# Two steps of VectorE swapped in the edge-mask loop of a two-layer gated graph network

## The chip, the cores and the metric

The kernel runs on one core of a Trainium2 chip. The metric is the device time of one execution in microseconds (us). The engines are named as the profile names them: PE is TensorE's matmul and PEld its weight load, DVE is VectorE, ACT is ScalarE, POOL is GpSimd, SP is SyncE, which here only issues DMAs.

## The reference

18,750 nodes with 64 features each, and 318,750 edges (source, destination, one noise value). With `h = relu(layernorm(x))`, the result is `x + h + x1 + x2`, where `x1` and `x2` come from two layers of this form (`row`, `col` are the ends of an edge):

```python
h1 = jax.nn.relu(f1 @ nbW + nbb)          # f1 = x[row]
h2 = jax.nn.relu(f2 @ selfW + selfb)      # f2 = x[col]
log_alpha = jnp.concatenate([h1, h2], axis=1) @ attW + attb
gate = jax.nn.sigmoid(jnp.log(u) - jnp.log1p(-u) + log_alpha)
mask = jnp.clip(gate * (ZETA - GAMMA) + GAMMA, 0.0, 1.0)[:, 0]
rowsum = jax.ops.segment_sum(mask, row, num_segments=N_NODES) + EPS_DEG
d_inv_sqrt = jnp.clip(rowsum ** (-0.5), 0.0, 10.0)
vals = mask * d_inv_sqrt[row] * d_inv_sqrt[col]
return jax.ops.segment_sum(vals[:, None] * f2, row, num_segments=N_NODES)
```

So each edge needs two node scores gathered, a mask computed from them, and the mask added up by row.

## The kernel before

The kernel first sorts the edges into groups (to about 1,850 us). Then each of two layers has four stages: the node scores (matmuls over all nodes), **the edge-mask loop**, the weighted messages of the edges, and their sum by row. The change is in the edge-mask loop alone, which runs from about 1,830 to 2,555 us in the first layer and from about 4,214 to 4,940 us in the second. The kernel also has a general path for other inputs (the `Else` branches), which is not taken here.

The mask loop works on T = 156 tiles of 2,048 edges (128 lanes by 16), two tiles at a time: TP = 78 pairs in each layer. Two sets of buffers alternate by `v` = 0, 1. The loop body of every engine holds two pairs; the first two pairs and the last two are written out in front of the loop and behind it (`steps`). Each engine runs its own program in order, and semaphores join them. For pair p the work is:

- SP (`load_local`, L431 to L439) loads the row positions (`rlo_d`, two tiles), the column positions (`crel_d`, two tiles), each spread to all 128 partitions, and two small tables (`b_window`). Each buffer has one copy per tile of a pair, so a load for pair p waits until the one-hot matrix of pair p - 1 has been made from the same buffer.
- DVE, `hots` (L1116, L1118): three one-hot matrices from these loads, each 128x2048. They are made two pairs ahead: the iteration of pair p makes those of p + 2. ACT, `odd_hot` (L743, L745): the fourth of them, also two pairs ahead.
- PE, `gather_local` (L1516, L1521): picks the scores with these one-hots, one pair ahead.
- DVE, `h_hots` (L1121): the one-hot of the row's high part, one pair ahead. `choose` (L1127, L1132): multiplies and sums, which gives the logits of pair p.
- ACT, `gates` (L757, L759): sigmoid and scaling of these logits. POOL, `split_masks` (L558 to L565): six small instructions on 128x32 elements that clip the mask, keep it, and split it into three bf16 parts. The last one raises `mask_split`.
- DVE, `lo_hots` (L1138): two one-hots of the row's low part. DVE, `weigh_rows` (L1145): waits for `mask_split` of pair p - 1 and multiplies its three mask parts into the high one-hots, two instructions of 128x1152. PE, `add_rows` (L1531): adds them into the row sums.

On DVE the iteration of pair p is therefore: `hots(p + 2)`, `weigh_rows(p - 1)`, `choose(p)`, `lo_hots(p)`, `h_hots(p + 1)`. The wait inside `weigh_rows` is the only one of DVE on POOL:

Of the kernel before, what the change touches and what calls it, by code (L numbers as in the profile page):

```python
# [58 lines left out]
def build(nc, x, src, dst, noise, params, out):  # L59
# [21 lines left out]
    with ctx:  # L81
# [220 lines left out]
        def wait(eng, semaphore, value):  # L302

            if not isinstance(value, int) or value > 0:
                eng.wait_ge(semaphore, value)
# [543 lines left out]
        def _(dve):  # L849
# [224 lines left out]
            for L in range(2):  # L1074
# [37 lines left out]
                def hots(p_, v):  # L1112
                    for u in range(2):
                        dve.wait_ge(lo_loaded[u], (L * TP + p_ + 1) * 16)
                        wait(dve, gathered[0], L * T + p_ * 2 + u - 3)
                        dve.tensor_scalar(q_hot[L][:, v, u, :], q_bc[:, u, :], pid[:, 0:1], None, ALU.is_equal).then_inc(one_hot_ready[0], 1)  # L1116
                    dve.wait_ge(crel_loaded[0], (L * TP + p_ + 1) * 16)
                    dve.tensor_scalar(col_hot[:, v, 0, :], crel_bc[:, 0, :], pid[:, 0:1], None, ALU.is_equal).then_inc(one_hot_ready[1], 1)  # L1118

                def h_hots(p_, v):  # L1120
                    dve.tensor_tensor(h_hot[:, v, :, :, :], hwin[:, :, :].unsqueeze(1).to_broadcast([P, 2, HW, CT]),  # L1121
                                      hb[:, bass.ds(p_ * 2 * CT, 2 * CT)].rearrange("p (u j) -> p u j", u=2).unsqueeze(2).to_broadcast([P, 2, HW, CT]), ALU.is_equal).then_inc(hi_one_hot_ready, 1)

                def choose(p_, v):
                    dve.wait_ge(gathered[0], L * T + p_ * 2 + 2)
                    dve.wait_ge(hi_one_hot_ready, L * TP + p_ + 1)
                    dve.tensor_tensor(chosen[:, v, :, 0:HW].rearrange("p (u j) n -> p u j n", u=2), psG[:, 2 * v:2 * v + 2, 0:CT * HW].rearrange("p u (j n) -> p u j n", n=HW),  # L1127
                                      h_hot[:, v, :, :, :].rearrange("p u n j -> p u j n"), ALU.mult).then_inc(selected[0], 1)
                    dve.wait_ge(selected[0], L * TP + p_ + 1)
                    dve.wait_ge(extras_ready, L * TP + p_ + 1)  # L1130
                    wait(dve, mask_ready, L * TP + p_ - 1)
                    dve.tensor_reduce(gate[:, v, :], chosen[:, v, :, :], AX.X, ALU.add).then_inc(logits_ready, 1)  # L1132

                def lo_hots(p_, v):
                    for u in range(2):
                        t = p_ * 2 + u
                        wait(dve, sums_added, L * T + t - 3)
                        dve.tensor_tensor(lo_hot[L][:, v, u, :, :], iota16[:, :, :],  # L1138
                                          lof[:, bass.ds(t * CT, CT)].unsqueeze(1).to_broadcast([P, P, CT]), ALU.is_equal).then_inc(lo_one_hot_ready, 1)

                def weigh_rows(p_, v):
                    dve.wait_ge(mask_split, L * TP + p_ + 1)
                    for u in range(2):
                        wait(dve, sums_added, L * T + p_ * 2 + u - 3)
                        dve.tensor_tensor(weighted[v][:, u, :, :, :], h_hot[:, v, u, :, :].unsqueeze(1).to_broadcast([P, 3, HW, CT]),  # L1145
                                          mask_parts[:, :, v, u * CT:(u + 1) * CT].unsqueeze(2).to_broadcast([P, 3, HW, CT]), ALU.mult).then_inc(weighted_ready, 1)

                def local_masks(i):
                    for v in range(2):
                        p_ = i * 2 + v  # L1150
                        if not isinstance(i, int) or p_ + 2 < TP:
                            hots(p_ + 2, v)
                        if not isinstance(i, int) or p_ > 0:
                            weigh_rows(p_ - 1, 1 - v)
                        choose(p_, v)
                        lo_hots(p_, v)
                        if not isinstance(i, int) or p_ + 1 < TP:
                            h_hots(p_ + 1, 1 - v)
# [26 lines left out]
                with dve.If(is_local):  # L1185
                    for v in range(2):
                        hots(v, v)
                    h_hots(0, 0)
                    local_masks(0)
                    steps(dve, 1, T // 4, local_masks)  # L1190
                    weigh_rows(TP - 1, 1)
                    dve.wait_ge(row_sums_ready, L + 1)
                    dve.tensor_reduce(abr[:, 0, :], psR[:, 1, 0:3 * HI].rearrange("p (m h) -> p h m", m=3), AX.X, ALU.add).then_inc(row_sums_kept, 1)
# [444 lines left out]
```

## Time and profile before

| quantity | value |
|---|---|
| time, three runs | 6453.6, 6455.86, 6460.83 us; median 6455.86 |
| the profiled execution's own time | 6455.86 us |
| its span, first to last instruction | 6454.1 us |
| DVE busy over the span | 5279.6 us (82%) |
| PE busy, PEld busy | 4433.2 us (69%), 3992.8 us (62%) |
| ACT, POOL busy | 2500.7 us (39%), 1241.8 us (19%) |
| mean granted clock of TensorE | 0.682 of full |

The profile shows one execution. Shares over the whole span mix stages with different limits. The span cut in 40 equal slices (161 us each) shows the stages: each digit is the busy share in tenths.

```profile
PE   3777777775878887355556767978885455557766
DVE  8999999996459998899976666079998999966666
POOL 0000000000013333000025444023332000035444
PEclk9777777775555555677778898555555667778888
```

The mask loops are the two stretches where POOL shows 3 and DVE 9 (slices 12 to 15 and 27 to 30, counted from 1 as 13 to 16 and 28 to 31).

### The profile page before, as it was taken

To read this page: it belongs to the slowest core of one execution; us is meant where nothing else is said; L and a number is where in the kernel's file an instruction comes from. 1 tells how busy PE (TensorE), PEld (TensorE's weight loads), DVE (VectorE), ACT (ScalarE), POOL (GpSimd) and SP (SyncE) were. 2 spreads that over 40 slices of the span, in tenths; PEclk is the share of its full clock that TensorE was granted. 3 is DMA by queue.
4 is the path that set the end of the run, shared out by engine and by line. 5 is a ranking of instruction groups with operands and counts; after the bars stand their busy time and mean duration, and the time that the engine had idled before them with its cause. 6 is when DMAs were issued, how large, how long until landed. Compare 5 with 4: busy or idle time off the path is not lost. (4 is left out here: it accounts for less than half of the span.)

```text
span 6454.1 us, 166440 instructions
## 1 busy us (share of the span) xinstructions
PE 4433.2 (69%) x58388; PEld 3992.8 (62%) x58388; DVE 5279.6 (82%) x10519; ACT 2500.7 (39%) x5126; POOL 1241.8 (19%) x1562
## 2 busy tenths in 40 slices
PE   3777777775878887355556767978885455557766
PEld 2666666664468887344446666578885354446666
DVE  8999999996459998899976666079998999966666
ACT  2666666662345554355520000445553455510000
POOL 0000000000013333000025444023332000035444
PEclk9777777775555555677778898555555667778888
DMA  2000000000456665799979988066665899979998
GB/s 67 0 0 0 0 0 0 0 0 9 12 190 232 233 234 169 260 333 333 332 245 250 248 245 233 0 216 231 232 233 161 286 332 331 333 232 252 250 251 227
DMA packets 438061, 1160.68 MB, mean 180 GB/s; under 512 B 211241, under 2 KB 216974, under 8 KB 437402
## 3 DMA queue, kind: packets, MB, share of 16 engines
q1 hardware_dynamic: 316671, 549.99, 27.3%
q0 software_dynamic: 75264, 354.33, 20.1%
q10 hardware_dynamic: 46036, 255.30, 10.4%
q8 instruction: 40, 0.66, 0.0%
q14 instruction: 50, 0.41, 0.0%
HBM read 936.26 MB, written 281.94 MB: 189 GB/s over the span
## 5 line engine op out<-in xcount | busy, mean ns | idle before, releaser
L1585 PE MATMUL psG<-y_window,area 128*128 128x64 bf16 x14976 | 678.2, 218 | 769.7 <-DVE area L1233 612.3
L1585 PEld LDWEIGHTS psG<-y_window,area 128*128 128x128 bf16 x14976 | 634.2, 115 | 814.0 <-issue 500.9
L1598 PE MATMUL psG<-work,edge 112*128 112x192 bf16 x7104 | 770.2, 277 | 393.2 <-DVE edge L1268 392.8
L1598 PEld LDWEIGHTS psG<-work,edge 112*128 112x128 bf16 x7104 | 726.7, 150 | 436.0 <-DVE edge L1268 350.2
L580 POOL DMA_INDIRECT work<-msg_d,widx x444 | 543.7, 1225 | 2063.6 <-issue 1633.9
L636 ACT ACTIVATE work<-iota,work 128x149 bf16<-128x149 f32 x2496 | 788.9, 406 | 0.0
L1407 PE MATMUL psG<-area,work 128*128 128x112 bf16 x2496 | 551.3, 390 | 337.7 <-DVE area L965 337.7
L1407 PEld LDWEIGHTS psG<-area,work 128*128 128x128 bf16 x2496 | 357.7, 149 | 486.3 <-issue 342.3
L1400 PE MATMUL psG<-work,merge 128*128 128x148 bf16 x4992 | 544.4, 293 | 69.8 <-ACT work L636 69.8
L1400 PEld LDWEIGHTS psG<-work,merge 128*128 128x128 bf16 x4992 | 527.7, 132 | 92.2 <-issue 66.3
L1268 DVE TENSOR_TENSOR edge<-y_edge,ids 112x2048 bf16<-112x2048 int16 x444 | 524.8, 1223 | 23.1
L810 ACT ACTIVATE work<-merge 128x1024 bf16<-128x1024 f32 x312 | 329.7, 1057 | 549.1 <-DVE merge L1243 549.1
L743 ACT ACTIVATE edge<-merge,npid 128x2048 bf16<-128x2048 uint16 x156 | 312.4, 2003 | 475.6 <-DMA merge<-crel_d 469.4
L805 ACT ACTIVATE work<-merge 128x1024 bf16<-128x1024 f32 x312 | 329.8, 1057 | 197.8 <-issue 93.1
L951 DVE SCALAR_TENSOR_TENSOR work<-merge,work,psG 128x148 bf16<-128x148 f32 x1248 | 367.6, 366 | 39.1 <-ACT work L627 39.1
L951 DVE SCALAR_TENSOR_TENSOR area<-merge,work,psG 128x148 bf16<-128x148 f32 x1248 | 367.6, 366 | 25.1 <-DVE work L946 18.2
L1247 DVE TENSOR_TENSOR work<-merge,work 128x1024 bf16<-128x1024 f32 x312 | 382.4, 1226 | 2.2 <-ACT work L810 2.2
L1238 DVE TENSOR_TENSOR merge<-psG,edge 128x1024 f32<-128x1024 f32 x312 | 380.1, 1218 | 2.6 <-PE psG L1585 2.6
L1243 DVE TENSOR_TENSOR merge<-merge,work 128x1024 f32<-128x1024 f32 x312 | 380.3, 1219 | 1.0 <-ACT work L805 1.0
L1263 DVE TENSOR_TENSOR ids<-work,shift 112x32 int16<-112x32 int16 x222 | 47.4, 214 | 363.4 <-DMA work<-msg_d,widx 363.4
L1598 PE MATMUL psG<-area,merge 112*128 112x192 bf16 x2304 | 250.0, 277 | 108.6 <-DVE merge L1268 108.6
L558 POOL TENSOR_SCALAR area<-area 128x32 f32<-128x32 f32 x156 | 64.1, 411 | 1315.4 <-ACT area L759 1315.4
(254 smaller groups left out, 8330.7 us busy)
## 6 DMA issues: line engine op xcount, KB each, us to landing
msg_d<-work ACTq DMA_DIRECT2D x312, 784.0 KB, 4.6
area<-rlo_d SPq DMA_DIRECT2D x312, 512.0 KB, 4.2
merge<-crel_d SPq DMA_DIRECT2D x312, 512.0 KB, 5.0
area<-crelp_d SPq DMA_DIRECT2D x312, 512.0 KB, 5.7
y_window<-y_d SPq DMA_DIRECT2D x312, 48.0 KB, 3.7
work<-msg_d,widx POOLq DMA_INDIRECT x444, 10.0
y_d<-cur SPq DMA_DIRECT2D x7, 1008.0 KB, 3.8
y_d<-work SPq DMA_DIRECT2D x7, 1008.0 KB, 4.8
```

Source lines behind the costliest of these rows:

```text
L580: pool.indirect_dma_start(out=windows[par][0:WP, g, :, :].rearrange("p s w -> p (s w)"), out_offset=None, in_=msg_d, in_offset=bass.Indire ...
L636: ins = act.activation(below[:, h, k, :], iota_all[:, :], ACT.Sign, bias=keyf[:, bass.ds(t * CT + k, 1)], scale=-1.0)
L805: act.activation(staged[:, u, :, 0:D], scaled[:, u % 2, :, :], ACT.Copy).then_inc(first_part, 1)
L951: ins = dve.scalar_tensor_tensor(picks[h][:, k, :], iota_half, keyf[:, bass.ds(t * CT + k, 1)], psG[:, h, 0:HB], ALU.is_equal, ALU.mult, a ...
L1238: dve.tensor_tensor(scaled[:, h, :, :], psG[:, 2 * h:2 * h + 2, :].rearrange("p a (j d) -> p (a j) d", d=D), ga[:, bass.ds(t * CT, CT)].un ...
L1243: dve.tensor_tensor(scaled[:, u % 2, :, :], scaled[:, u % 2, :, :], staged[:, u, :, 0:D], ALU.subtract).then_inc(rest_ready, 1)
L1247: dve.tensor_tensor(staged[:, u, :, 2 * D:MW], scaled[:, u % 2, :, :], staged[:, u, :, D:2 * D], ALU.subtract).then_inc(third_part, 1)
L1268: dve.tensor_tensor(q_one_hots[s][0:WP, g, :, :], iota_rows[0:WP, :, :], ids[0:WP, s, g * WIN:(g + 1) * WIN].unsqueeze(1).to_broadcast([WP ...
L1400: ins = pe.matmul(psG[:, h, 0:HB], sides[:, s, :], below[:, h, k, s:s + HB], start=s == 0 and k == 0, stop=s == 1 and k == CT - 1)
L1407: ins = pe.matmul(psG[:, 2 + h, 0:RECS * CT], place[:, h, :, k], spread_rec[:, h, :, :, k], start=k == 0, stop=k == CT - 1)
L1585: ins = pe.matmul(psG[:, 2 * h + k // CH, k % CH * D:(k % CH + 1) * D], col_one_hots[:, h, k * P:(k + 1) * P], y_window[:, h, m * D:(m + 1 ...
L1598: ins = pe.matmul(psG[:, slot_, 0:MW], q_one_hots[slot_][0:WP, g, :, s], windows[slot_][0:WP, g, s, 0:MW], start=g == 0 and s == 0, stop=g ...
```

## The change

In every iteration of DVE's mask loop, `weigh_rows` of the pair before now stands ahead of `hots` of the pair after next. Nothing is added or removed; PE, ACT, POOL and SP keep their programs.

```diff
                 def local_masks(i):
                     for v in range(2):
                         p_ = i * 2 + v
+                        if not isinstance(i, int) or p_ > 0:
+                            weigh_rows(p_ - 1, 1 - v)
                         if not isinstance(i, int) or p_ + 2 < TP:
                             hots(p_ + 2, v)
-                        if not isinstance(i, int) or p_ > 0:
-                            weigh_rows(p_ - 1, 1 - v)
                         choose(p_, v)
                         lo_hots(p_, v)
                         if not isinstance(i, int) or p_ + 1 < TP:
                             h_hots(p_ + 1, 1 - v)
```

DVE's program in front of the loop of the first layer, as a difference (+ is the changed kernel). `area<-area` and `edge<-area` of L1145 are the two buffers of `weigh_rows`; L1116 and L1118 are `hots`.

```order
 L1138 TENSOR_TENSOR cur<-iota,edge 128x2048 x2
 L1121 TENSOR_TENSOR area<-hwin,edge 128x768
+L1145 TENSOR_TENSOR area<-area 128x1152 x2
 L1116 TENSOR_SCALAR cur<-area,pid 128x2048 x2
 L1118 TENSOR_SCALAR edge<-merge,pid 128x2048
-L1145 TENSOR_TENSOR area<-area 128x1152 x2
 L1127 TENSOR_TENSOR edge<-psG,area 128x32x24
 L1132 TENSOR_REDUCE area<-edge 128x32
```

The two instructions of L1145 now follow L1121 at once, and the three of `hots` stand between them and L1127.

Inside the loop, second pair of the body, with what each instruction waits for. Before:

```order
L1121 TENSOR_TENSOR area<-hwin,edge 128x768
L1114 ISA
L305 ISA [waits lo_loaded0]
L1116 TENSOR_SCALAR cur<-area,pid 128x2048 [waits gathered_r]
L305 REGISTER_ALU [waits lo_loaded1]
L1116 TENSOR_SCALAR cur<-area,pid 128x2048 [waits gathered_r]
L1118 TENSOR_SCALAR edge<-merge,pid 128x2048 [waits crel_loaded0]
L1145 TENSOR_TENSOR area<-area 128x1152 [waits sums_added,mask_split]
L1145 TENSOR_TENSOR area<-area 128x1152 [waits sums_added]
```

The same place in the changed kernel:

```order
L1121 TENSOR_TENSOR area<-hwin,edge 128x768
L1145 TENSOR_TENSOR area<-area 128x1152 [waits sums_added,mask_split]
L1145 TENSOR_TENSOR area<-area 128x1152 [waits sums_added]
L1114 ISA
L305 ISA [waits lo_loaded0]
L1116 TENSOR_SCALAR cur<-area,pid 128x2048 [waits gathered_r]
L305 REGISTER_ALU [waits lo_loaded1]
L1116 TENSOR_SCALAR cur<-area,pid 128x2048 [waits gathered_r]
L1118 TENSOR_SCALAR edge<-merge,pid 128x2048 [waits crel_loaded0]
```

The instruction that waits for `mask_split` has moved ahead of the two L1116 and the L1118, which now queue behind that wait.

The head of the loop body in the changed kernel, its first pair:

```order
L310 UNCONDITIONAL_BRANCH
L310 ISA
L305 ISA [waits mask_split]
L1145 TENSOR_TENSOR edge<-area 128x1152 [waits sums_added]
L305 REGISTER_ALU
L1145 TENSOR_TENSOR edge<-area 128x1152 [waits sums_added]
L1114 ISA
L305 ISA [waits lo_loaded0]
L1116 TENSOR_SCALAR cur<-area,pid 128x2048 [waits gathered_r]
```

Here the wait for `mask_split` is an instruction of its own ahead of L1145, as it was before the change; it now comes first in the body instead of behind `hots`.

## Rows read from the trace of the kernel before

**Rows 1.** Mask loops: us, then busy of PE, PEld, DVE, ACT, POOL, clock, DMA share.
```profile
1862.44:2530.30 667.86, 591.99 (x11840) 587.43 (x11840) 650.97 (x740) 363.41 (x445) 245.66 (x444) 0.50 0.69 232
4244.20:4914.45 670.25, 591.94 (x11840) 587.39 (x11840) 650.68 (x740) 363.39 (x445) 245.03 (x444) 0.50 0.69 231
```
**Rows 2.** Timeline, one pair inside the loop: start us, length, engine, line, tiles [idle before].
```profile
2055.28 1.09 DVE L1132 TENSOR_REDUCE area<-edge 128x32 f32<-128x896 f32 x1
...
2057.24 0.41 POOL L558 TENSOR_SCALAR area<-area 128x32 f32<-128x32 f32 x1 [5.11 <-ACT area L759]
2057.86 0.85 POOL L559 COPY edge<-area 128x32 f32 x1 [0.22 <-POOL area L558]
2058.57 0.56 DVE L1121 TENSOR_TENSOR area<-hwin,edge 128x768 bf16<-128x768 bf16 x1
2058.66 0.53 POOL L562 CAST area<-area 128x32 bf16<-128x32 f32 x1
2059.05 1.40 DVE L1116 TENSOR_SCALAR cur<-area,pid 128x2048 bf16<-128x2048 uint16 x2
...
2060.37 0.74 DVE L1118 TENSOR_SCALAR edge<-merge,pid 128x2048 bf16<-128x2048 uint16 x1
...
2060.67 0.55 POOL L565 TENSOR_TENSOR area<-area 128x32 bf16<-128x32 f32 x1
...
2061.25 1.43 DVE L1145 TENSOR_TENSOR area<-area 128x1152 bf16<-128x1152 bf16 x2
...
2062.59 1.62 DVE L1127 TENSOR_TENSOR edge<-psG,area 128x768 f32<-128x768 f32 x1
...
2064.24 1.09 DVE L1132 TENSOR_REDUCE area<-edge 128x32 f32<-128x896 f32 x1
```
**Rows 3.** Timeline of the next pair, the first of the loop body: POOL's last and L1145.
```profile
2069.63 0.55 POOL L565 TENSOR_TENSOR area<-area 128x32 bf16<-128x32 f32 x1
...
2070.33 1.43 DVE L1145 TENSOR_TENSOR edge<-area 128x1152 bf16<-128x1152 bf16 x2 [0.25 <-POOL area L565]
```
**Rows 4.** Timeline behind the loop, where no `hots` is left to make.
```profile
2530.30 1.43 DVE L1145 TENSOR_TENSOR area<-area 128x1152 bf16<-128x1152 bf16 x2
...
2536.59 0.56 DVE L1121 TENSOR_TENSOR area<-hwin,edge 128x768 bf16<-128x768 bf16 x1
2536.68 0.54 POOL L562 CAST area<-area 128x32 bf16<-128x32 f32 x1
...
2537.36 0.24 POOL L563 TENSOR_TENSOR area<-area 128x32 f32<-128x32 f32 x1 [0.15 <-POOL area L562]
...
2538.09 0.24 POOL L565 TENSOR_TENSOR area<-area 128x32 bf16<-128x32 f32 x1
2538.36 1.43 DVE L1145 TENSOR_TENSOR edge<-area 128x1152 bf16<-128x1152 bf16 x2 [1.22 <-POOL area L565]
...
2546.41 1.43 DVE L1145 TENSOR_TENSOR area<-area 128x1152 bf16<-128x1152 bf16 x2 [1.22 <-POOL area L565]
```
**Rows 5.** Line L1145 in the first layer: min/median/max ns, first and last start.
```profile
L1145 DVE TENSOR_TENSOR area<-area x78: 751/756/760, 1862.4 to 2547.1; 128x1152 bf16<-128x1152 bf16 x78
```
**Rows 6.** Timeline: SP's loads of column tiles (L437), and ACT's work behind them.
```profile
2055.21 0.33 SPq L437 DMA_DIRECT2D merge<-crel_d  x1
...
2060.51 2.00 ACT L743 ACTIVATE edge<-merge,npid 128x2048 bf16<-128x2048 uint16 x1 [3.14 <-DMA merge<-crel_d]
...
2061.14 0.33 SPq L437 DMA_DIRECT2D merge<-crel_d  x1
...
2062.55 1.92 ACT L745 ACTIVATE edge<-edge 128x2048 bf16<-128x2048 bf16 x1
...
2064.49 0.33 SPq L437 DMA_DIRECT2D merge<-crel_d  x1
...
2065.36 0.32 ACT L757 ACTIVATE area<-area,attb 128x32 f32<-128x32 f32 x1 [0.90 <-DVE area L1132]
```
**Rows 7.** DMA issues from 1875 to 2525 us: KB each, median us to landing.
```profile
merge<-crel_d SPq DMA_DIRECT2D x144, 512.0 KB, 5.0
```

## The prediction, on record before the changed kernel was run

> **What bounds the kernel now.** I read the page's slices first: the change touches only the two stretches in which DVE shows 9 and POOL 3. Then the busy time by stretch [rows 1]: in the first layer's loop DVE is busy 650.97 of 667.86 us (97%), PE 592 (89%), ACT 363, POOL 246, and the granted clock is 0.50, TensorE's lower level, throughout. That looks like a loop bounded by DVE's work. The timeline says a little more. Follow one pair [rows 2]: the logits are ready when L1132 ends at 2056.37 (2055.28 + 1.09). ACT turns them into gates, POOL starts at 2057.24 and its last instruction, L565, ends at 2061.22. L1145 starts at 2061.25, 0.03 later. DVE's own previous instruction, L1118, had ended at 2061.11. So L1145 starts by POOL's clock already, and so it does in the next pair, where L565 ends at 2070.18, L1145 starts at 2070.33 and the trace marks 0.25 us of idle DVE before it, released by POOL [rows 3].
>
> That makes a ring: L1132 ends, then ACT and POOL, 4.88 us (2061.25 - 2056.37), then L1145, L1127 and L1132 in a row, which end at 2065.33, 4.08 us after L1145's start. The sum, 8.96, is the distance of this pair; with the 0.15 hand-over instead of 0.03 the other pair of the body has about 9.08. The mean over the loop: 667.86 us from the first L1145 of the layer to the one at 2530.30, 74 distances, is 9.025 us [rows 1, 4]. DVE does `lo_hots`, `h_hots` and `hots` during the 4.88 us in which the ring is away from it. Ring and DVE work are equally long almost to the tenth: DVE has work for 650.97 / 74 = 8.8 us a pair, and the ring takes 9.0.
>
> **The change, part by part.** It removes and adds no instruction. It moves `hots` from the shadow of POOL's chain into the ring, behind L1145 and ahead of L1127, L1132. Three terms follow.
>
> 1. *What enters the ring.* Two L1116 and one L1118. From starts: 2059.05 to 2060.37 is 1.32 for the two L1116, though they take 1.40: the next instruction starts 0.08 before the end. L1118 takes 0.74, less 0.08. That is 1.32 + 0.66 = 1.98 us for each pair [rows 2]. The waits of `hots` (`lo_loaded`, `crel_loaded`, `gathered`) cost nothing, see ACT and SP below.
>
> 2. *What leaves it.* POOL's chain becomes shorter, because the last three of its six instructions (L563, L564, L565) ran beside `hots`. In the loop L565 takes 0.55 us [rows 2]. Behind the loop, where there is no `hots` beside the same POOL instructions, L563 and L565 take 0.24 each, L565 ends at 2538.33, and L1145 starts 0.03 later, after 1.22 us in which DVE stood idle [rows 4]. The section "Who interferes with whom" of the Trainium skill's page "SBUF — State Buffer" says why: VectorE and GpSimd share a pair of SBUF ports, and whoever holds it makes the other wait until its instruction is done. By that rule the chain must shorten once `hots` stands elsewhere, and the trace agrees (0.24 against 0.55). Without it the ring would keep its 4.88 to 5.00 us; that is rival A.
>
> 3. *The new distance.* The stretch behind the loop is the new order with `hots` left out: L1121, idle, L1145, L1127, L1132, L1138, L1121. Its distance, 2530.30 to 2538.36, is 8.06, and the next, to 2546.41, is 8.05 [rows 4]. In it DVE is idle 1.22. With `hots` put between L1145 and L1127 the distance is 8.05 + 1.98 = 10.03. One correction: in the first pair of the loop body a separate wait instruction stands ahead of L1145 in both orders, and there L1145 followed L565 by 0.15 instead of 0.03 [rows 2, 3]. Half of the pairs pay this 0.12, mean 0.06. New distance 10.09, against 9.025.
>
> *The count.* Each layer has 77 distances from the first L1145 to the last pair's. Before: 74 of 9.025 and three without `hots` (8.06, 8.05 and one shorter). After: iteration 1 to 75 has `hots` behind its L1145, so 75 distances of 10.09 and the last two as they are. Difference per layer: 75 x 10.09 - 667.86 - 8.06 = 756.8 - 675.9 = 80.8 us. The first L1145 (1862.4 [rows 5]) waits for POOL in both orders and does not move. The second layer's stretch is 670.25 us, one irregularity of about 2.4 us longer [rows 1], which I keep. Two layers: +162 us.
>
> *What is not late.* ACT's `odd_hot` has its own ring: the load issued at 2055.21, L743 at 2060.51, L745 until 2064.47, then the next load at 2064.49: 9.28 us here, 8.96 with the median landing of 5.0 [rows 6, 7]. It is nearly as tight as the other, but 10.09 clears it. SP, however, issues that load in order behind loads that wait for `hots`, and `hots` now comes later against the gates. With L1145 at 0, the two L1116 start at 1.34 and L1118 ends at 3.4. In the trace SP issues the even column load right behind L1118's end (2061.14) and the odd one 3.35 us later, where it waited for L745 [rows 6]; so 3.35 is the most that SP needs. Then the odd load goes out at 6.8 at the latest, L743 starts 5.3 later, L745 ends at 16.0. The gates that queue behind it on ACT are those of two pairs on: their L1132 ends at 10.09 + 1.34 + 1.98 + 1.65 + 1.09 = 16.15. It just fits even so, and by an estimate that SP is free some 1 us sooner the slack is that of before, 0.90 [rows 6], or more. PE adds the rows of a pair right behind L1145 and gathers; it has 592 / 74 = 8.0 us of work [rows 1] in now 10.09. `hots` also queues behind the wait for `mask_split` now; who waits for `hots` is PE's gather, which is about a pair ahead of its use, and SP's loads, just covered.
>
> *Bounds.* Not shown by any row is a `hots` directly behind L1145. From below: L562, which still takes 0.54 beside L1121 [rows 4], shrinks to 0.24 as the others did, if the phases drift so that it meets no DVE instruction: 0.3 less, 9.8. From above: the register instructions between the two L1116, which the sequencer could work off early before but now meets only after the long wait, may become visible, some 0.1 each as the 0.12 above, for three of them 0.3 more, 10.4. I take 10.09, because the stretch behind the loop shows all but 1.98 of it. 0.3 us for each of 150 distances is 45 us.
>
> The sum is made against the profiled execution's own time, 6455.86 us, which is the median of the three runs as well: 6455.86 + 162 = 6618, so 6618 us, +2.5%.
>
> **The rivals.**
>
> *A, POOL's chain stays as long.* If 0.24 behind the loop had another cause (the code written out there, or DMA silence), the ring would be 4.94 + 1.34 + 1.98 + 1.65 + 1.09 = 11.0 us, +1.98 for 150 distances, +297: 6753 us. For it: that stretch moves almost no data. Against: the POOL instructions of the distance 2530.30 to 2538.36 are still those of the loop body, and L562 beside L1121 takes 0.54 in both places [rows 2, 4].
>
> *B, ACT's column one-hots become the bound.* The odd column load lands too late for the gates behind it. For it: ACT idles 3.14 us for that load already [rows 6]. The price: the path spans two pairs, so each 1 us beyond the slack adds 0.5 us a pair, 75 us over 150; with 1 us, 6693 us. Against: a median of 5.0 [rows 7] and a lower load on the DMA engines, as the same bytes are spread over 12% more time.
>
> *C, not slower.* The wait at L1145 nearly vanishes, because with `hots` gone POOL's chain ends by the time L1121 ends. DVE's own work then decides: with L1145 directly behind L1121 a pair takes 10.09 - 1.28 = 8.81 us, 0.21 less than before, 32 us in 150, 6424 us. The point from which it is not slower: L1132's end to L565's end within about 2.9 us, where it is 4.85 in the loop; behind it, with L1121 again 2.20 behind L1132's end, it is 2.20 + 1.74 = 3.94. Against: POOL starts 0.87 after L1132 and L558, L559 and L562 alone bring it to 2.8, beside `lo_hots` and `h_hots`, which do not move; then three instructions of some 0.24 and the gaps between them follow [rows 2, 4].
>
> **How the numbers follow.** Forecast (ring with a short POOL chain, 9.8 to 10.4 a pair) 0.86; A 0.05; B 0.05; C 0.04, of which a quarter lies within 0.2%. What this kernel's measurement can tell from no change is about 0.2%, 13 us. Faster 0.03, same 0.01, slower 0.96. The forecast's own range is 6575 to 6665; it leaves out most of the rivals, 0.14 together. The drift of L562 has little for it, so the range given is 6585 to 6665.
>
> **What would show it.** In the changed profile L1145 has idle time of about 1.2 us before each of its pairs, released by POOL L565 (before, 0.25 in every second one [rows 3]); L563, L564 and L565 have medians near 0.24, L562 stays near 0.53, L559 near 0.85; distances of L1145 are 10.0 to 10.2; L1116 follows L1145 with no idle time; ACT still waits for L1132 before L757; the granted clock of the stretch stays 0.50. DVE's busy time is unchanged within a few us. The forecast is wrong if L563 and L565 still take 0.5, if L743's wait for the load is gone while L757 waits for nothing, or if any stage outside the two loops moves by more than 10 us.

## The result and the profile after

| | before | changed |
|---|---|---|
| median of the runs timed together | 6458.34 us (6453.60 to 6468.73, 4 runs) | 6641.65 us (6623.27 to 6645.11, 4 runs) |
| the profiled execution | 6455.86 us, span 6454.1 | 6641.64 us, span 6639.7 |

The ratio on record is 1.0275, 95% interval [1.0252, 1.0299] (the two medians alone would give 1.0284): slower by 2.7%. The forecast was 6618 us (+2.5%), range 6585 to 6665.

The page of the changed kernel, the slices of the span (166 us each):

```profile
PE   3777777774967777355557667967777255547776
DVE  8999999995378888999966665078888899976666
POOL 0000000000012222000034454012222000024544
PEclk6777777775555555677778887555555677778888
```

In the mask loops DVE shows 8 where it showed 9, and POOL 2 where it showed 3. DVE has become idle, and POOL does the same work in less time. The stretches between the first L1145 and the one behind the last `hots`, with 75 distances in each (columns as in rows 1):

```profile
1861.19:2619.08 757.89, 599.80 (x12000) 595.11 (x12000) 658.04 (x751) 367.18 (x450) 181.34 (x450) 0.50 0.62 205
4349.14:5109.86 760.72, 600.02 (x12000) 595.33 (x12000) 658.06 (x750) 367.69 (x450) 180.03 (x450) 0.50 0.61 204
```

757.89 / 75 is 10.105 us a pair in the first layer, 760.72 / 75 is 10.143 in the second; before it was 9.025 and 9.057 [rows 1]. DVE's work is unchanged, 658.04 / 75 = 8.8 us a pair. One pair in the loop, the answer to rows 2 and 3:

```profile
2049.68 2.36 DVE L1138 TENSOR_TENSOR cur<-iota,edge 128x2048 bf16<-128x2048 bf16 x2
...
2050.63 0.41 POOL L558 TENSOR_SCALAR area<-area 128x32 f32<-128x32 f32 x1 [6.94 <-ACT area L759]
...
2051.26 0.85 POOL L559 COPY edge<-area 128x32 f32 x1 [0.22 <-POOL area L558]
2051.96 0.56 DVE L1121 TENSOR_TENSOR area<-hwin,edge 128x768 bf16<-128x768 bf16 x1
2052.05 0.54 POOL L562 CAST area<-area 128x32 bf16<-128x32 f32 x1
2052.74 0.24 POOL L563 TENSOR_TENSOR area<-area 128x32 f32<-128x32 f32 x1 [0.15 <-POOL area L562]
2053.12 0.21 POOL L564 CAST area<-area 128x32 bf16<-128x32 f32 x1
2053.47 0.24 POOL L565 TENSOR_TENSOR area<-area 128x32 bf16<-128x32 f32 x1
2053.86 1.43 DVE L1145 TENSOR_TENSOR edge<-area 128x1152 bf16<-128x1152 bf16 x2 [1.34 <-POOL area L565]
...
2055.21 1.41 DVE L1116 TENSOR_SCALAR cur<-area,pid 128x2048 bf16<-128x2048 uint16 x2
...
2056.53 0.74 DVE L1118 TENSOR_SCALAR edge<-merge,pid 128x2048 bf16<-128x2048 uint16 x1
2057.20 1.58 DVE L1127 TENSOR_TENSOR edge<-psG,area 128x768 f32<-128x768 f32 x1
...
2063.89 1.43 DVE L1145 TENSOR_TENSOR area<-area 128x1152 bf16<-128x1152 bf16 x2 [1.23 <-POOL area L565]
```

DVE has nothing to do from the end of L1121 (2052.52) to 2053.86, released by POOL. L563 and L565 take 0.24 us instead of some 0.54, L562 beside L1121 still takes 0.54. From L1145 to L1127 are now 3.34 us (2053.86 to 2057.20), where they were 1.34 [rows 2]: `hots` put 2.0 us into the ring. Over the loop of the first layer POOL's last instructions read, first in the kernel before (busy us, mean ns of one, idle before):

```profile
L565 POOL TENSOR_TENSOR area<-area 128x32 bf16<-128x32 f32 x75 | 40.5, 540 | 10.9
L563 POOL TENSOR_TENSOR area<-area 128x32 f32<-128x32 f32 x74 | 40.2, 544 | 11.2 <-POOL area L562 10.3
```

and in the changed kernel:

```profile
L562 POOL CAST area<-area 128x32 bf16<-128x32 f32 x75 | 38.5, 513 | 0.0
...
L563 POOL TENSOR_TENSOR area<-area 128x32 f32<-128x32 f32 x75 | 18.3, 244 | 11.3 <-POOL area L562 8.8
L565 POOL TENSOR_TENSOR area<-area 128x32 bf16<-128x32 f32 x75 | 18.1, 241 | 10.9
```

The loops from the first L1145's start to the last one's grew from 692.4 to 774.3 us and from 694.8 to 777.2 us, together by 164.3 us. The span grew by 185.6. So 21 us lie outside the changed loops, which the swap alone does not explain; the first experiments are about them.

### The profile page after: what moved, and what is told of

The parts are those of the page before. It is cut to its first block and busy times, and to the rows that moved or that the text cites. A ratio compares the mean times of both kernels' runs of the same rounds, so it can differ in the third digit from the quotient of the medians.

```text
span 6639.7 us, 166476 instructions
## 1 busy us (share of the span) xinstructions
PE 4464.0 (67%) x58388; PEld 4020.8 (61%) x58388; DVE 5275.7 (79%) x10519; ACT 2499.6 (38%) x5126; POOL 1104.2 (17%) x1562
## 3 DMA queue, kind: packets, MB, share of 16 engines
q0 software_dynamic: 75264, 354.33, 19.8%
## 5 line engine op out<-in xcount | busy, mean ns | idle before, releaser
L1598 PE MATMUL psG<-work,edge 112*128 112x192 bf16 x7104 | 796.2, 283 | 386.6 <-DVE edge L1268 385.4
L1598 PEld LDWEIGHTS psG<-work,edge 112*128 112x128 bf16 x7104 | 751.4, 151 | 430.5 <-DVE edge L1268 352.3
L558 POOL TENSOR_SCALAR area<-area 128x32 f32<-128x32 f32 x156 | 68.4, 438 | 1620.0 <-ACT area L759 1620.0
```

Source lines behind the costliest of these rows:

```text
L1598: ins = pe.matmul(psG[:, slot_, 0:MW], q_one_hots[slot_][0:WP, g, :, s], windows[slot_][0:WP, g, s, 0:MW], start=g == 0 and s == 0, stop=g ...
```

## The experiments

The edits are shown against the kernel before, and where it is said so against the changed one. "Both loops" is the sum, over the two layers, of the time from the first L1145 to the last in the run's own profile (1387.2 us before, 1551.5 changed); the expectations count to the first L1145 of the last pair, 1.4 us less in both kernels (1385.8 and 1550.1). It is the finer measure, since the whole program scatters by more than the four first runs of before showed: in the three later groups the same kernel ran from 6459.36 to 6500.56, 6450.40 to 6486.12 and 6463.71 to 6502.26 us. Each ratio is to the kernel before as timed in the same group. Distances "a pair" are those of the first layer; the second layer's are up to 0.1 us longer.

| run | median us | ratio to before, 95% interval | both loops us |
|---|---|---|---|
| changed kernel again | 6642.94 | 1.0258 [1.0235, 1.0281] | 1549.7 |
| swap in the first layer only | 6552.88 | 1.0118 [1.0094, 1.0143] | 1468.7 |
| swap in the second layer only | 6549.44 | 1.0108 [1.0087, 1.0128] | 1468.6 |
| old order, POOL's copy last | 6427.10 | 0.9929 [0.9908, 0.9950] | 1348.9 |
| one one-hot behind `weigh_rows` | 6564.29 | 1.0143 [1.0115, 1.0171] | 1476.8 |
| two one-hots behind | 6580.14 | 1.0158 [1.0121, 1.0194] | 1496.2 |
| new order, POOL's copy last | 6573.82 | 1.0164 [1.0135, 1.0193] | 1499.3 |
| new order, `h_hots` behind too | 6655.60 | 1.0291 [1.0261, 1.0322] | 1576.4 |
| one behind, row loads first | 6517.78 | 1.0063 [1.0047, 1.0080] | 1433.2 |
| kernel before again | 6470.56 | 0.9985 [0.9971, 1.0000] | 1387.2 |

**1. The changed kernel again.** No edit.

> The changed kernel once more, for a second profile and more times. The two mask loops together took 1550.1 us in its first profile against 1385.8 before, +164.3; the rest of the program took 21 us more than before, nearly all in the sum by row of the first layer (737.4 against 717.6 us) and the node scores behind it (177.0 against 171.4). Theory S (the rest is a scatter of the granted clock from execution to execution): loops again +164 within 2, but this stage anywhere between 715 and 740 us, so a total between 6620 and 6645. Theory C (the longer loop systematically leaves TensorE with a lower clock behind it): the stage is again near 737 us and the total near 6640.

Both loops 1549.7 us, +162.5. The sum by row of the first layer took 719.6 us this time, not 737, in a total of 6625.03 for that execution. Timed in the same group, the medians of the two kernels differ by 164.1 us (6642.94 and 6478.84), as much as the loops alone. The scatter of theory S is there, theory C's repeated 737 is not.

**2 and 3. The swap in one layer.**

```diff
-                        if not isinstance(i, int) or p_ > 0:
+                        if L == 0 and (not isinstance(i, int) or p_ > 0):
                             weigh_rows(p_ - 1, 1 - v)
                         if not isinstance(i, int) or p_ + 2 < TP:
                             hots(p_ + 2, v)
+                        if L != 0 and (not isinstance(i, int) or p_ > 0):
+                            weigh_rows(p_ - 1, 1 - v)
```

(against the changed kernel; the second run has 1 in place of 0)

> The swap in the first layer's loop alone. Ring theory: 75 distances of 10.1 instead of 9.03 in one loop: +82 us, 6540. If the first layer's longer loop is what lowers the clock behind it (theory C), the sum by row and the node scores of the first layer take 24 us more as well: 6564, and the other run with the second layer alone does not show them. Theory S: +82 with a scatter of some 20 that does not go with the layer.

> The swap in the second layer's loop alone. Ring theory: +82 us, 6540. Theory C: exactly +82, since everything up to the second loop is as before, and what is behind the second loop was no longer in the changed kernel (1514 against 1516 us). Theory S: +82, with the same scatter as the run with the first layer alone.

Each gives half: the loop with the swap takes 773.3 (first layer) or 776.7 us (second), the other one stays at 695.4 or 691.9. By the ratios they cost 1.18% and 1.08% of some 6479 us, 76 and 70 us, each with about 15 us of uncertainty, so 82 is inside. The sum by row of the first layer and the node scores behind it (they belong to the second layer) took 719.8 and 177.1 us where the loop ahead of them was lengthened, and 727.2 and 175.6 where it was not. That is the wrong way round for theory C.

The stages outside the loops in the profiles, with TensorE's granted clock in the sum by row:

| profile | sum by row, layer 1 | its clock | node scores behind it | sum by row, layer 2 |
|---|---|---|---|---|
| before | 717.6 | 0.87 | 171.4 | 729.6 |
| before again | 725.2 | 0.84 | 178.6 | 730.6 |
| changed | 737.4 | 0.83 | 177.0 | 728.5 |
| changed again | 719.6 | 0.85 | 178.5 | 729.3 |
| first layer only | 719.8 | 0.84 | 177.1 | 736.7 |
| second layer only | 727.2 | 0.86 | 175.6 | 739.2 |
| POOL's copy last | 722.0 | 0.86 | 179.0 | 727.2 |
| one behind | 736.2 | 0.85 | 178.8 | 733.7 |
| two behind | 735.1 | 0.85 | 174.9 | 731.4 |
| new order, copy last | 717.7 | 0.85 | 174.9 | 728.5 |
| `h_hots` behind too | 720.4 | 0.85 | 175.1 | 740.4 |
| one behind, loads first | 731.5 | 0.85 | 175.4 | 727.3 |

The sum by row lies anywhere from 717.6 to 737.4 us in the first layer and 727.2 to 740.4 in the second, with no order by length of the mask loop. The first profile of before happened to have the lowest sum by row of the first layer and the lowest node scores behind it, the first profile of the changed kernel the highest sum. The span less both loops is 5,067 and 5,081 us in the two profiles of before, 5,088 and 5,073 in the two of the changed kernel, and 5,065 to 5,096 over all twelve. What makes an execution long or short there is not settled, and theory S's granted clock is not shown to be the cause: it goes with the time only loosely (0.85 in 717.7 and in 736.2).

**4. The old order with POOL's copy last.**

```diff
+                        wait(pool, mask_ready, L * TP + p_)
                         pool.wait_ge(gate_ready, (L * TP + p_) * 2 + 2)
                         pool.nop(nofuse=True)
                         step(1, pool.tensor_scalar(mask_now[:, :], gate[:, v, :], 1.0, None, ALU.min))
-                        pool.tensor_copy(ga[:, cols], mask_now[:, :]).then_inc(mask_ready, 1)
...
                         pool.tensor_tensor(mask_parts[:, 2, v, :], mask_rest, mask_parts[:, 1, v, :], ALU.subtract).then_inc(mask_split, 1)
+                        pool.tensor_copy(ga[:, cols], mask_now[:, :]).then_inc(mask_ready, 1)
```

> The kernel before, DVE's order untouched, but POOL's copy of the mask (0.85 us in the loop) comes behind the instruction that raises mask_split instead of second of six. Ring theory: the old order is bound by POOL's chain by a narrow margin, and the chain now ends before L1118 does. Then DVE's own work decides, 8.8 us a pair instead of 9.04: -36 us, 6420; or, if ACT's ring through the column load (8.96 to 9.28 us in one pair of the trace) takes over, about -10 us, 6447. If DVE's work and not POOL's chain bounded the loop before: no change, within 5 us. POOL's wait for its own earlier copy is expected to cost nothing.

(The added wait keeps POOL's first instruction from overwriting the mask before the copy has read it.) Both loops 1348.9 us, -38.3, 8.79 us a pair in the first layer; the ratio is 0.9929. So the loop before was bound by POOL's chain, and with some slack there DVE's own work decides. DVE's waits for POOL from 1900 to 2500 us (us in total, times, longest), before and in this run:

```profile
DVE edge L1145 <- POOL area L565: 7.9, 32, 0.3
DVE edge L1146 <- POOL area L565: 0.5, 2, 0.2
```

The wait for `mask_split` is not DVE's only one on POOL, as the description of the kernel has it: `choose` waits for `mask_ready`, which the moved copy raises, before its reduction. That one asks for the copy of two pairs back, and in the first layer the reduction follows its multiply by the same 0.03 us before and in this run, so it costs nothing here. Busy time from 1900 to 2500 us in this run (columns as in rows 1):

```profile
1900.00:2500.00 600.00, 546.35 (x10909) 542.16 (x10908) 595.40 (x683) 334.87 (x413) 219.90 (x410) 0.50 0.72 239
```

and in the kernel before, same stretch:

```profile
1900.00:2500.00 600.00, 532.18 (x10605) 528.11 (x10604) 584.75 (x664) 326.39 (x401) 219.94 (x398) 0.50 0.69 233
```

DVE is now busy 99% and does 683 instructions in the time of 664. This version beats both kernels. ACT's ring did not take over: its 8.96 was no floor, with the column loads landing in 4.8 us (median) here. The few longer distances, up to 10.18, are in the 8.79.

**5. One one-hot behind `weigh_rows`.** `hots` gets an argument that names which of its three one-hots to make:

```diff
-                            hots(p_ + 2, v)
+                            hots(p_ + 2, v, (0, 1))
                         if not isinstance(i, int) or p_ > 0:
                             weigh_rows(p_ - 1, 1 - v)
+                        if not isinstance(i, int) or p_ + 2 < TP:
+                            hots(p_ + 2, v, (2,))
```

> Of the three one-hots of hots, the two L1116 stay ahead of weigh_rows and only the third (the 0.66 us of L1118) goes behind it. Ring theory with blocked POOL instructions (each of POOL's instructions ends 0.1 us behind the DVE instruction that it meets): counted from the end of the logits' sum, L563 ends 3.5 beside the first L1116, L564 ends 4.15 beside the second, L565 meets nothing and ends at 4.55, weigh_rows starts at 4.6 to 4.7, and a pair takes 4.63 + 4.08 + 0.66 = 9.37 us against 9.04: the two loops together 1386 + 50 = 1436 us by the profile. Rival: POOL's pace is its own in the loop (0.55 each whatever DVE does): 9.04 + 0.66 = 9.70, 1386 + 99 = 1485. Rival: only DVE's work counts: 1386, no change.

1476.8 us and 9.59 us a pair: none of the three. DVE's waits from 1900 to 2560 us in this run (us in total, times, longest; L1118 is `hots`' row one-hot here and L1149 `weigh_rows`):

```profile
DVE cur L1118 <- DMA area<-rlo_d: 33.4, 44, 1.9
DVE edge L1149 <- POOL area L565: 5.9, 14, 0.6
DVE cur L1118 <- PE psG L1527: 5.8, 7, 0.9
DVE area L1149 <- POOL area L565: 5.3, 11, 0.5
```

DVE waits for a load that the theory had left out, mostly before the second row one-hot. Four rows of SP and DVE show the path:

```profile
2273.93 0.74 DVE L1122 TENSOR_SCALAR edge<-merge,pid 128x2048 bf16<-128x2048 uint16 x1
...
2274.70 0.33 SPq L437 DMA_DIRECT2D merge<-crel_d  x1
...
2276.40 0.33 SPq L435 DMA_DIRECT2D area<-rlo_d  x1
...
2281.27 0.82 DVE L1118 TENSOR_SCALAR cur<-area,pid 128x2048 bf16<-128x2048 uint16 x1 [0.56 <-DMA area<-rlo_d]
```

The moved one-hot (L1122) frees the buffer of the even column load, SP issues that load at 2274.70 and only then, in its fixed order, the second row load at 2276.40, which the next pair's L1118 needs at once. Run 9 tests this.

**6. Two one-hots behind.** The same edit with `(0,)` ahead and `(1, 2)` behind.

> Of the three one-hots of hots, one L1116 stays ahead of weigh_rows; the second L1116 and the third one-hot (1.32 us) go behind it. Ring theory with blocked POOL instructions: L563 ends 3.5, L564 and L565 meet nothing, L565 ends 4.25, weigh_rows at 4.3 to 4.4: a pair takes 4.34 + 4.08 + 1.32 = 9.74, the two loops 1386 + 105 = 1491 us. Rival with POOL's own pace: 9.04 + 1.32 = 10.36, 1386 + 198 = 1584.

1496.2 us and 9.73 a pair, against 1491 and 9.74 expected, 1584 and 10.36 by the rival.

**7. The new order with POOL's copy last.** The edit of run 4 on the changed kernel.

> The changed order together with POOL's copy of the mask moved behind mask_split. Ring theory: the second of POOL's instructions then waits for lo_hots in the copy's place, the third for L1121, and the last two run freely: L565 ends 3.6 behind the logits' sum instead of 3.95, a pair takes 3.69 + 4.08 + 1.98 = 9.75, the two loops 1551 - 55 = 1496 us. If POOL's instructions were not held up by DVE, the whole 0.85 of the copy would go: 9.27, 1551 - 128 = 1423.

1499.3 us and 9.75 a pair, against 1496 and 9.75. Of the copy's 0.85 us only 0.36 leave the ring. The timeline shows who takes its place:

```profile
2274.83 2.36 DVE L1139 TENSOR_TENSOR cur<-iota,edge 128x2048 bf16<-128x2048 bf16 x2
...
2276.45 0.81 POOL L562 CAST area<-area 128x32 bf16<-128x32 f32 x1 [0.26 <-POOL area L559]
2277.12 0.56 DVE L1122 TENSOR_TENSOR area<-hwin,edge 128x768 bf16<-128x768 bf16 x1
2277.41 0.36 POOL L563 TENSOR_TENSOR area<-area 128x32 f32<-128x32 f32 x1 [0.15 <-POOL area L562]
```

L562 ends at 2277.26, 0.07 after `lo_hots` (2277.19), and L563 at 2277.77, 0.09 after L1122 (2277.68, `h_hots`). L562 takes 0.81 beside `lo_hots`, 0.54 beside `h_hots` in the changed kernel, and 0.20 where nothing runs (run 8). L563 beside the same L1122 takes only 0.36, since it starts later in it: what counts is how long the DVE instruction still runs.

**8. `h_hots` behind `weigh_rows` as well.** On the changed kernel, where the `h_hots(0, 0)` in front of the loop goes too:

```diff
                             weigh_rows(p_ - 1, 1 - v)
+                        h_hots(p_, v)
                         if not isinstance(i, int) or p_ + 2 < TP:
                             hots(p_ + 2, v)
                         choose(p_, v)
                         lo_hots(p_, v)
-                        if not isinstance(i, int) or p_ + 1 < TP:
-                            h_hots(p_ + 1, 1 - v)
```

> The changed order with h_hots (L1121, 0.48 us) moved behind weigh_rows as well, so that only lo_hots runs while ACT and POOL have the ring. It makes the ring 0.48 longer, but by the theory frees POOL's third instruction, which then ends 0.3 sooner: the chain ends at 3.67 instead of 3.95, a pair takes 10.12 + 0.48 - 0.28 = 10.3, the two loops 1551 + 27 = 1578 us. If L1121 does not hold POOL up: 10.6, 1551 + 72 = 1623.

1576.4 us and 10.27 a pair, against 1578 and 10.3. With no DVE instruction left beside it, L562 is as short as the others:

```profile
2276.26 0.85 POOL L559 COPY edge<-area 128x32 f32 x1 [0.22 <-POOL area L558]
...
2277.06 0.20 POOL L562 CAST area<-area 128x32 bf16<-128x32 f32 x1
2277.42 0.24 POOL L563 TENSOR_TENSOR area<-area 128x32 f32<-128x32 f32 x1 [0.15 <-POOL area L562]
```

**9. As run 5, with both row loads ahead of the column loads on SP.**

```diff
-                        wait(sp, one_hot_ready[0], L * T + t - 1)
-                        sp.dma_start(q_bc[:, u, :], spread(rlo_d, t)).then_inc(lo_loaded[u], 16)
+                        for w in ((0, 1) if u == 0 else ()):
+                            wait(sp, one_hot_ready[0], L * T + t + w - 1)
+                            sp.dma_start(q_bc[:, w, :], spread(rlo_d, t + w)).then_inc(lo_loaded[w], 16)
```

> As the run with one one-hot behind weigh_rows, which took 9.59 us a pair instead of 9.37, with DVE idle 0.6 us before the second L1116 for its row load. SP now issues both row loads of a pair ahead of its column loads. Theory: that idle time came from the order of SP's queue, in which the second row load stood behind the first column load, and that one behind the moved one-hot. Then the idle time before L1116 goes, a pair takes 9.37 and both loops some 1440 us instead of 1477. Rival: the landing time of the row load itself is the cause (DMA load): the idle time stays, 1477.

1433.2 us and 9.33 a pair, against 1440 and 9.37. DVE's waits in the same stretch are now those for POOL alone (L1150 is `weigh_rows`, L566 POOL's last):

```profile
DVE edge L1150 <- POOL area L566: 22.3, 36, 1.2
DVE area L1150 <- POOL area L566: 17.0, 35, 0.5
```

**10. The kernel before again.** No edit.

> The kernel before, for a second profile: how far its stages outside the mask loops scatter by themselves. Both loops 1387 us within 2. The sum by row of the first layer was 717.6 and the node scores behind it 171.4 us in the first profile, the lowest of all nine profiles so far (up to 737.4 and 179.0). If that was chance, this profile has other values inside that span; if the kernel before has them systematically, they come again.

Both loops 1387.2 us, the sum by row 725.2, the node scores 178.6: chance, then.

## Why the prediction held, and where it did not

- **What bounds the loop.** Shown. The margin was as narrow as read: freeing POOL's chain gives 0.24 us a pair and no more (run 4), down to DVE's 8.8, and DVE's waits for POOL all but go.
- **What enters the ring, 1.98 us.** From L1145 to L1127 it is 2.00 more. The sizes 0.66 and 1.32 for parts of it gave the right distances in runs 9 and 6.
- **What leaves it.** L563 and L565 fell from some 0.54 to 0.24 as behind the loop. Runs 6 to 9 vary which POOL instructions meet DVE ones, and their four distances in the first layer came out within 0.05 us of the ring with held-up instructions. The rival A (11.0 us a pair) missed by 0.9, its like in the expectations of runs 6 to 9 by 0.3 to 0.6. In the first loop of all twelve profiles a POOL cast or copy that meets a DVE instruction ends 0.07 us after it and a two-input one 0.10 (medians; L558 alone 0.145), whether it takes 0.36 or 0.85: it is held until that end, not slowed in proportion. The section "Who interferes with whom" of the Trainium skill's page "SBUF — State Buffer" states an exclusive lock on the SBUF ports that the two engines share, held for the whole instruction, and these ends agree with it. The page ties the lock to VectorE instructions with two SBUF inputs or in a two-port mode; the one-input L1116 and L1118 held POOL up too (0.54), and which mode they ran in no run here shows.
- **The new distance.** 10.09 forecast, 10.105 in the first layer. In the second it is 10.143. Neither of the step's bounds came: L562 stays at 0.54 in all but 3 of 70 pairs, and L1116 follows L1145 with no idle time.
- **The count** gave +162; the loops' difference is 164.3 in the first pair of profiles and 162.5 in the second profile of the changed kernel.
- **A reading that was wrong.** The step took the second layer's 2.4 us for one irregularity. It is none: nearly every second distance there is 0.09 longer than its counterpart in the first layer, in both kernels (9.05 for 8.96, 10.13 for 10.04), and a pair of rows of the changed kernel shows where, between L1127 and L1132 in the first pair of the loop body:

```profile
4768.62 1.61 DVE L1127 TENSOR_TENSOR edge<-psG,area 128x768 f32<-128x768 f32 x1
4770.35 1.09 DVE L1132 TENSOR_REDUCE area<-edge 128x32 f32<-128x896 f32 x1
```

  1.73 us apart, where the first layer has 1.62 (2057.20 to 2058.82). The cause of the 0.1 was not tested. It hardly mattered to the sum, since it is the same before and after.
- **What is not late.** Rival B did not come, but the slack was mis-sized. The step said 0.90 or more between ACT's one-hot and the logits. In the first loop of the kernel before, ACT idled for L1132 ahead of L757 in all 74 pairs, 1.1 us each; in the changed one in 59 of 75, 0.6 us a pair over all, and in 11 of the other 16 it was late, by up to 0.69 us. Before and changed (us in total, times):

```profile
  DVE area L1132: 81.2, 74
  DVE area L1132: 46.0, 59
```

  The landing that the step reckoned to stay at 5.0 us or fall, for the lower DMA load, rose:

```profile
merge<-crel_d SPq DMA_DIRECT2D x144, 512.0 KB, 5.4
```

  against 5.0 before [rows 7]. SP now often needn't wait for ACT before the odd column load and issues it 0.43 (2069.13 and 2069.56) to 1.2 us behind the row load of the same size; that this makes it slower is likely and was not tested by itself. The landings go with it: in the changed kernel (1875 to 2525 us) the 45 column loads issued under 0.6 us behind a row load landed in 5.9 us (median), the 68 issued 1.0 to 1.3 behind in 5.3. In run 9 (same stretch), where 2.4 us or more lie between them, it is

```profile
merge<-crel_d SPq DMA_DIRECT2D x139, 512.0 KB, 3.9
```

  The few distances of 10.2 to 10.5 in the changed loops cost 1 to 2 us in all. With ACT's part some tenths longer, more of the pairs would have been late.
- **The total.** 6618 against 6641.65. The loops are right to 2 us; the other 21 us lie in stages that the swap does not touch, and the range, made for the width of the ring alone, happened to have room for them: that part is luck. The profile that the sum stood on had the shortest first sum by row and the shortest node scores behind it of all twelve, and the first profile of the changed kernel the longest sum by row. The sign in the list of what would show the forecast wrong, a stage outside the loops that moves by over 10 us, came (+19.8) and did not mean what it was said to mean. The assumed 0.2% of noise rested on three runs that happened to lie close; 0.5% would have been nearer.

## What to carry to other kernels

A wait put early in an engine's program holds up everything behind it. Ask what work stood ahead of it and how long the awaited chain is: here 2.0 us of one-hots hid in a chain of 4.9, and in front of them the wait costs their whole length less what the chain gains (2.0 less 0.9, measured 1.08 a pair). When the chain is the bound, take out of it what its last consumer doesn't need, as POOL's copy: one moved line, with the wait that it needs, gave 0.7%. And when an instruction is moved, follow the loads that its buffer's release starts, in the order of the queue that issues them (run 5).

## What the runs showed that I had not expected

The same POOL instruction on 128x32 elements (the cast L562) takes 0.20 us with no DVE instruction beside it, 0.54 beside one of 128x768 and 0.81 beside one of 128x2048, because it ends when that one has ended, so a chain on POOL has no duration of its own. A stage that nothing touched differs by 20 us (717.6 to 737.4) from one execution to the next while each mask loop repeats within 1 us. And the 512 KB column loads landed 0.4 us later although the DMA engines' share fell from 0.69 to 0.62.
